# Graph attention with a layer norm: numerators summed head by head, denominator steps through PSUM, the last norm step on ScalarE

**Profile.** How to read it: one execution, slowest core, us unless ns; L and a number is a source line. 1 busy time by engine, 2 the same in 40 slices (tenths; PEclk the granted TensorE clock), 3 DMA queues, 4 the chain that set the end, 5 groups by cost and what they waited for, 6 DMA issues and landing times.

```text
span 2696.5 us, 57457 instructions
## 1 busy us (share of the span) xinstructions
PE 2585.8 (96%) x23910; PEld 1210.5 (45%) x23910; DVE 2219.1 (82%) x2157; ACT 2235.1 (83%) x2942; POOL 2239.2 (83%) x1064
## 2 busy tenths in 40 slices
PE   7979999999999999999999999999999999999996
PEld 6833333345443543535444454435444454445443
DVE  3377877888889889888888888898898889898886
ACT  2269999889887988889878998879878898789885
POOL 1058888989988898889988899889988899889984
PEclk9999999999999999999999999999999999999998
DMA  5333334434343434434434433433435343333431
GB/s 141 124 67 31 26 25 33 56 26 47 31 72 25 40 33 48 56 28 45 32 40 56 40 34 31 72 30 35 40 40 64 25 43 29 42 31 33 40 33 40
DMA packets 149731, 120.21 MB, mean 45 GB/s; under 512 B 5344, under 2 KB 137696, under 8 KB 149472
## 3 DMA queue, kind: packets, MB, share of 16 engines
q0 software_dynamic: 139776, 83.90, 34.9%
q1 hardware_dynamic: 9696, 32.64, 3.8%
HBM read 300.94 MB, written 16.91 MB: 118 GB/s over the span
## 4 chain that ended last, share of the span: by engine, by line
PE 72%; DVE 11%; ACT 10%; issue 6%; DMA 1%; SPq 0%; DVEq 0%; POOL 0%; ACTq 0%; POOLq 0%
PE psum L822 52%; ACT mask L420 8%; DVE e L701 7%; PE psum L858 5%; PE psum L748 4%; PE psum L841 3%; PE psum L863 3%; PE psum L778 2%; PE psum L784 2%; ACT W L407 1%; DVE z L679 1%; ACT adjT L369 1%; DVE t L624 1%; PE psum L755 0%; PE psum L878 0%
## 5 line engine op out<-in xcount | busy, mean ns | idle before, releaser
L701 DVE SCALAR_TENSOR_TENSOR e<-r,q,psum 128x1024 f32<-128x1024 f32 x1664 | 2014.6, 1273 | 361.1 <-ACT adjT L369 358.3
L420 ACT ACTIVATE mask<-e,negq 128x1024 uint8<-128x1024 f32 x1792 | 1921.6, 1148 | 278.8 <-PE psum L863 278.8
L822 PE MATMUL psum<-e,W 128*32 128x512 f32 x16384 | 2081.1, 595 | 65.5 <-DVE e L701 32.7
L822 PEld LDWEIGHTS psum<-e,W 128*32 128x32 f32 x16384 | 776.5, 110 | 1034.0 <-issue 632.8
L318 POOL TENSOR_SCALAR e<-r,q 128x1024 f32<-128x1024 f32 x384 | 1095.6, 2853 | 116.7 <-PE psum L841 105.6
L328 POOL TENSOR_TENSOR e<-e,adjT 128x1024 f32<-128x1024 f32 x384 | 922.3, 2402 | 31.0 <-ACT adjT L369 7.5
L858 PE MATMUL psum<-mask,wM 128*8 128x512 bf16 (+1 forms) x3584 | 467.4, 379 | 0.0
L282 POOL DMA_DIRECT2D adj<-in_adj x256 | 200.1, 782 | 149.1 <-PE psum L748 143.8
L863 PE MATMUL psum<-adjT,wA 128*30 128x512 fp8e4 x1024 | 270.1, 394 | 0.0
L858 PEld LDWEIGHTS psum<-mask,wM 128*8 128x8 bf16 (+1 forms) x3584 | 161.1, 88 | 164.5 <-issue 98.2
L369 ACT COPY adjT<-psum 128x512 f32<-128x512 f32 x256 | 137.7, 594 | 42.3 <-PE psum L748 42.3
(11 more groups left out here) (91 smaller groups left out, 512.7 us busy)
## 6 DMA issues: line engine op xcount, KB each, us to landing
adj<-in_adj POOLq DMA_DIRECT2D x256, 256.0 KB, 7.0
r<-r_rows SPq DMA_DIRECT2D x7, 2048.0 KB, 10.4
e<-in_x SPq DMA_DIRECT2D x16, 512.0 KB, 3.6
y_rows<-e POOLq DMA_DIRECT2D x16, 512.0 KB, 2.9
z<-y_rows POOLq DMA_DIRECT2D x16, 512.0 KB, 7.9
out<-z SPq DMA_DIRECT2D x16, 512.0 KB, 2.6
z<-in_L_gnn_weight SPq DMA_DIRECT2D x1, 256.0 KB, 2.7
sumT<-in_L_gnn_proj_w SPq DMA_DIRECT2D x1, 256.0 KB, 8.5
```

What stands on the lines that cost most here:

```text
L420: nc.scalar.activation(mask[:, S % 2 * H + h, :, 1], e[:, e_slot(S, h), :], ACT.Sign, bias=negq[:, s, h:h + 1]).then_inc(mask_ready, 1)
L701: nc.vector.scalar_tensor_tensor(e[:, e_slot(S, h), :], r[:, c % 2, h, :], q[:, s, h:h + 1], words[:, :, s % I], ALU.max, ALU.mult).then_i ...
L822: ins = nc.tensor.matmul(psum[h * DT:(h + 1) * DT, a * NK + k, :], W[:, s, h, k * DT:(k + 1) * DT], e[:, e_slot(S, h), a * HB:(a + 1) * HB ...
```

**Timings so far.**

| what | value |
|---|---|
| time, median of 3 runs (lowest to highest) | 2696.55 us (2695.76 to 2698.17) |
| time of the profiled execution | 2698.26 us |
| its span | 2696.5 us |
| TensorE busy | 2585.8 us, 96% |
| VectorE busy | 2219.1 us, 82% |
| ScalarE busy | 2235.1 us, 83% |
| GpSimd busy | 2239.2 us, 83% |
| chain that ended last, by engine | TensorE 72%, VectorE 11%, ScalarE 10% |
| scores on VectorE (L701), 1664 of them | 2014.6 us busy, 1273 ns each |
| masks on ScalarE (L420), 1792 of them | 1921.6 us busy, 1148 ns each |
| a ScalarE copy of 128x256 (L376) | 372 ns |
| weighting on ScalarE (L458), 448 of 128x32 | 86.1 us busy |

**Task.**

```python
support = (x @ weight).reshape(-1, H, D).transpose(1, 0, 2)
f1 = einsum('hnd,hd->hn', support, weight_u)[:, None, :]
f2 = einsum('hnd,hd->hn', support, weight_v)[:, :, None]
masked = leaky_relu(f1 + f2, 0.2) * adj
mask = masked != 0
m = max(where(mask, masked, -inf), axis=2)          # 0 where a row has none
e = where(mask, exp(masked - m), 0)
attn = e / e.sum(axis=2)                            # 0 where the sum is 0
out = einsum('hnm,hmd->hnd', attn, support).reshape(-1, H * D)
out = out + bias + x @ proj_w.T + proj_b
y = layernorm(x + out)
```

**Modification.** Numerators: the four column tiles of a bank now hold both halves of the rows and both 32-feature parts of one head, and a bank belongs to a head; TensorE waits for each head by itself and releases it after its four matmuls. At the end of a chunk the banks are copied one by one. The weighting takes 64 features of a head at once. Of the small arrays of the denominator steps most now lie in a PSUM bank, each step has an operand there or is a reduction, and there are 16 steps instead of 17. For all chunks but the last, the last step of the norm is an activation on ScalarE (scale `rstd`, bias `-mean * rstd`) instead of a step on VectorE. The additions of the residual and the statistics move to other tiles of the next chunk.

```diff
-        dn = sb("dn", [P, 4 * J, H], fp32)
-        dZ = sb("dZ", [P, 2 * J, H], fp32)
-        t1 = sb("t1", [P, H, 2 * J], fp32)
...
+        scratch = psum[:, TB, :]
+        dm = scratch[:, 0:64].rearrange("p (n g) -> p n g", g=4)
+        dZ = scratch[:, 96:128].rearrange("p (m h) -> p m h", h=H)
+        t1 = scratch[:, 160:192].rearrange("p (h m) -> p h m", h=H)
...
+        PIECES = H + 1
+        ROUNDS = 1 + H
...
-                act.wait_ge(half_summed, c + 1)
-                copy_banks(0, NK)
+                for h in range(H):
+                    act.wait_ge(e_used, ((c + 1) * MT - 1) * H + h + 1)
+                    copy_banks(h, h + 1)
                 act.wait_ge(e_used_last, (c + 1) * GC)
-                copy_banks(NK, 2 * NK)
...
-                for j in range(J):
-                    for h in range(half * 2, half * 2 + 2):
-                        ins = nc.scalar.activation(z[:, a, j, h * D + k * DT:h * D + (k + 1) * DT],
-                                                   psum[:, turn_bank(c, 1 + i), j * P + h * DT:j * P + (h + 1) * DT],
+                for j in range(half * J // 2, (half + 1) * J // 2):
+                    for a in range(2):
+                        ins = nc.scalar.activation(z[:, a, j, h * D:(h + 1) * D],
+                                                   psum[:, turn_bank(c, 1 + i), j * P + a * D:j * P + (a + 1) * D],
                                                    ACT.Copy, scale=rden[:, h, a * J + j:a * J + j + 1])
...
+            def normalise(c, a):
+                act.wait_ge(nmr_ready, c + 1)
+                for j in range(J):
+                    k = a * J + j
+                    ins = nc.scalar.activation(z[:, a, j, :], z[:, a, j, :], ACT.Identity, bias=nmr[:, k:k + 1],
+                                               scale=rstd[:, k:k + 1])
+                ins.then_inc(out_ready, 1)
...
-                if i == 14:
-                    ins = nc.vector.tensor_scalar(gtz[:, :, :], dif[:, :, :], 0.0, None, ALU.is_gt)
+                if i == 13:
+                    ins = nc.vector.tensor_scalar(gtz_sb[:, :, :], dif, 0.0, None, ALU.is_gt)
...
+            def shift(c):
+                dve.wait_ge(rstd_ready, c + 1)
+                nc.vector.scalar_tensor_tensor(nmr[:, :], mv[:, :, 0], -1.0, rstd[:, :], ALU.mult, ALU.mult).then_inc(nmr_ready, 1)
...
-                    if h < 2 and 53 <= s < 53 + J:
-                        normalise(c - 1, (s - 53) * 2 + h)
+                    if h == 0 and s == 52:
+                        shift(c - 1)
...
-            def numerators(c, s, a):
-                for k in range(NK):
-                    for h in range(H):
-                        S = c * MT + s
-                        if a == 0 and k == 0:
-                            if (S, h) in place:
-                                pe.wait_ge(e_ready, place[S, h] + 1)
-                            else:
-                                pe.wait_ge(e_ready_last, place_last[S] + 1)
-                        ins = nc.tensor.matmul(psum[h * DT:(h + 1) * DT, a * NK + k, :], W[:, s, h, k * DT:(k + 1) * DT],
+            def numerators(c, s, h):
+
+                S = c * MT + s
+                if (S, h) in place:
+                    pe.wait_ge(e_ready, place[S, h] + 1)
+                else:
+                    pe.wait_ge(e_ready_last, place_last[S] + 1)
+                for a in range(2):
+                    for k in range(NK):
+                        t = a * NK + k
+                        ins = nc.tensor.matmul(psum[t * DT:(t + 1) * DT, h, :], W[:, s, h, k * DT:(k + 1) * DT],
                                                e[:, e_slot(S, h), a * HB:(a + 1) * HB], start=(s == 0), stop=(s == MT - 1),
                                                skip_group_check=True)
-                        if a == 1 and k == NK - 1:
-                            ins.then_inc(e_used, 1)
-                        if a == 0 and k == NK - 1 and h == H - 1 and s == MT - 1:
-                            ins.then_inc(half_summed, 1)
+                ins.then_inc(e_used, 1)
...
-                    for a in range(2):
+                    for h in range(H):
                         if c and s == 0:
-                            pe.wait_ge(sumT_ready, (c - 1) * PIECES + a + 1)
-                        numerators(c, s, a)
+                            pe.wait_ge(sumT_ready, (c - 1) * PIECES + h + 1)
+                        numerators(c, s, h)
```

More of the change, by code:

```diff
@@ L88, in build @@
         mask_bf = sb("mask", [P, H + HM, NC], bf16)
-        sumT = sb("sumT", [P, 2 * NK + 1, HB], fp32)
+        sumT = sb("sumT", [P, H + 1, HB], fp32)
         z = sb("z", [P, 2, J, F], fp32)
@@ L101, in build @@
         rstd = sb("rstd", [P, 2 * J], fp32)
+        nmr = sb("nmr", [P, 2 * J], fp32)
         dall = sb("dall", [P, 4 * J, DT], fp32)
-        dm = sb("dm", [P, 4 * J, 4], fp32)
-        dn = sb("dn", [P, 4 * J, H], fp32)
-        dN = sb("dN", [P, 2 * J, H], fp32)
-        dZ = sb("dZ", [P, 2 * J, H], fp32)
+        dN_sb = sb("dN", [P, 2 * J, H], fp32)
         dE = sb("dE", [P, 2 * J, ER], fp32)
-        t1 = sb("t1", [P, H, 2 * J], fp32)
[L109 to L114, removed]
+        t2_sb = sb("t2", [P, H, 2 * J], fp32)
+        ez_sb = sb("ez", [P, H, 2 * J], fp32)
+        gtz_sb = sb("gtz", [P, H, 2 * J], fp32)
         rden = sb("rden", [P, H, 2 * J], fp32)
@@ L146, in build @@
         psum = ctx.enter_context(nc.psum_tensor("psum", [P, 8, HB], fp32))
-        DBANK, TB, XB = 2 * NK, 2 * NK + 1, 2 * NK + 2
+        DBANK, TB, XB = H, H + 1, H + 2
         words = psum[:, XB:XB + 2, :].rearrange("p b n -> p (b n)").bitcast(fp8).rearrange("p (n b) -> p n b", b=I)
-        PIECES = 3
-        ROUNDS = 1 + 2 * NK
+        scratch = psum[:, TB, :]
+        dm = scratch[:, 0:64].rearrange("p (n g) -> p n g", g=4)
+        dZ = scratch[:, 96:128].rearrange("p (m h) -> p m h", h=H)
+        t1 = scratch[:, 160:192].rearrange("p (h m) -> p h m", h=H)
+        den = scratch[:, 224:256].rearrange("p (h m) -> p h m", h=H)
+        ex = scratch[:, 256:288].rearrange("p (h m) -> p h m", h=H)
+        dif = scratch[:, 288:320].rearrange("p (h m) -> p h m", h=H)
+        pos = scratch[:, 320:352].rearrange("p (h m) -> p h m", h=H)
+        PIECES = H + 1
+        ROUNDS = 1 + H
         x_loaded = [sem(f"x_loaded{b}") for b in range(2)]
@@ L192, in build @@
         e_used_last = sem("e_used_last")
-        half_summed = sem("half_summed")
         masks_zero = sem("masks_zero")
@@ L203, in build @@
         den_part = sem("den_part")
+        nmr_ready = sem("nmr_ready")
         stats_ready = sem("stats_ready")
@@ L211, in build @@
         block = ctx.enter_context(nc.Block())
-        DEN_STEPS = 17
+        DEN_STEPS = 16
         NP = len(POOL_TILES)
@@ L297, in add_Y @@
             def add_Y(c, a):
-                pool.wait_ge(turn_taken, c * ROUNDS + 1 + NK * (a + 1))
+                pool.wait_ge(turn_taken, c * ROUNDS + 1 + (H if c < CH - 1 else H // 2 * (a + 1)))
                 pool.dma_start(z[:, a, :, :], y_in_v[c, a], accum_op=ALU.add).then_inc(y_added[a], 16)
@@ L351, in _ @@
                                 load_unit(u)
-                    if c and s in (25, 33):
-                        add_Y(c - 1, (s - 25) // 8)
+                    if c and s in (32, 36):
+                        add_Y(c - 1, (s - 32) // 4)
             for a in range(2):
@@ L448, in attend @@
             def attend(c, i, half):
-                a, k = i // NK, i % NK
+                h = i
                 if half == 0:
@@ L471, in rest @@
                     take_denominators(c)
-                for i in range(2 * NK):
+                for i in range(H):
                     for half in range(2):
@@ L477, in rest @@
                     deviation(c)
+                for a in range(2):
+                    if s == 53 + 4 * a:
+                        normalise(c, a)
             for c in range(CH):
@@ L602, in denominator_part @@
                         dve.wait_ge(turn_taken, c * ROUNDS)
-                    ins = nc.vector.tensor_reduce(dm[:, :, :], dall[:, :, ER:M2].rearrange("p n (g x) -> p n g x", x=PARTS),
+                    ins = nc.vector.tensor_reduce(dm, dall[:, :, ER:M2].rearrange("p n (g x) -> p n g x", x=PARTS),
                                                   AX.X, ALU.add)
@@ L607, in denominator_part @@
                 if i == 1:
-                    ins = nc.vector.tensor_reduce(dn[:, :, :], dall[:, :, M2:M2 + H * PARTS].rearrange("p n (h x) -> p n h x", x=PARTS),
+                    ins = nc.vector.tensor_reduce(dN_sb[:, :, :], dall[:, :, M2:M2 + H * PARTS].rearrange("p (x m) (h y) -> p m h x y", x=2, y=PARTS),
+                                                  AX.XY, ALU.add)
+                if i == 2:
+                    ins = nc.vector.tensor_reduce(dZ, dall[:, :, M2 + H * PARTS:M2 + AR].rearrange("p (x m) h -> p m h x", x=2),
@@ L609, in denominator_part @@
```

(67 more changed lines are left out.)

**Estimate beforehand.** TensorE was taken to bound most of the kernel; 7 x 11.5 = 80 us from VectorE's small work, plus 0 to 40 us for numerators head by head, led to 2612 us, 8 times in 10 between 2565 and 2662.

**Effect.** The kernel now needs 4.7% less time.

The changed kernel takes 2569.63 us (2568.34 to 2571.06) against 2697.36 us before, 127.7 us less: a ratio of 0.9526, 95% interval 0.951 to 0.9543. That is near the low end of the predicted range, and 43 us more gain than the predicted 84.6.

The account below looks back on a forecast made before the run.

Parts of the forecast that it names:

- VectorE's small work: Denominator steps and normalisation in four groups of each chunk: 6 us saved on the steps, 5.5 us on the norm, per chunk.
- in undisturbed groups TensorE hardly waits: Groups of four node tiles, 18.46 us each: the chain runs through TensorE alone, so numerators head by head gain little there.
- the new order: Numerators head by head: TensorE need not hold all four heads before it starts; counted at 0 to 40 us.
- sum of 80 us: Savings on denominator steps and normalisation together: 7 x 11.5 = 80 us over seven chunks.
- the early release: Numerators: buffers come free earlier when worked head by head; no size of its own, within the 0 to 40 us.
- the slow steps wait for GpSimd: VectorE's small SBUF to SBUF steps, 1994 ns against about 0.2 us, wait for GpSimd; steps with a PSUM operand do not.
- The norm on ScalarE: Norm groups: eight normalisations, 7.9 us, leave VectorE; ScalarE pays eight activations of about 0.37 us; 5.5 us a chunk kept.
- The way to a slower kernel: Four waits per step break TensorE's stream: 0.2 us in each of 512 steps, 102 us, ending near 2719 us; slower: 0.07.
- The end of the last chunk: End of the kernel's last chunk: changes by a microsecond or two.

**Why the prediction had the direction right and the gain too small.**

**The main cause of the outcome.** The change gains 127.7 us from two sources of similar size. TensorE starts each head by itself: with the old numerators and all else as changed the kernel took 2627.9 us, so this order is worth 58.3 us on top of the rest. VectorE's small work got out of the way (denominator steps in PSUM, last norm step on ScalarE, with the smaller edits that go with them): the same kernel with the old numerators lies 70.8 us below the kernel before (2698.7 us). With the order, but with the steps in SBUF and the last norm step on VectorE, the kernel took 2637.4 us, 61.3 us less. 61.3 + 70.8 = 132.1 us, a little more than the whole gain; both kernels keep the 16 denominator steps in place of 17 and the moved tiles of residual and statistics, so these may be counted twice.

**The step that failed: "in undisturbed groups TensorE hardly waits".** The prediction gave the new order 0 to 40 us, on the ground of these groups, and put nothing of it into its sum of 80 us. It measured 58.3 us on top of the rest. (A chunk is 1024 rows of the result, and it is summed in 16 groups of four node tiles. The nine groups between the denominator steps and the norm's last step stand for the undisturbed ones; of VectorE's small work they carry the statistics.) The chain of waits of the kernel before shows TensorE in these groups from end to end, and the matmul row of the numerators shows 65.5 us of idle time in the whole kernel. Both hide a stop that recurs: after the adjacency is turned, VectorE makes the four heads of the first tile in about 1.2 us each, and the old order took all four in its first round of matmuls, so the weight loads stood for 0.59 us in the group looked at. The waits view of the kernel before had it, in the row of the weight loads: in the nine undisturbed groups of one chunk they waited 7.0 us for scores, in 13 waits. With the old order and everything else changed it was still 7.3 us, and after the change 0.9 us. The nine groups went from 168.24 to 164.68 us. Against the old order they gained 3.84 us, which makes 27 us in seven chunks, within the 0 to 40. The rest lies where the prediction counted nothing for the order: the groups with denominator steps and the norm gained 1.39 and 3.15 us a chunk from it, 32 us in seven. How the norm groups gain from it is not shown. When TensorE was made to wait for all four heads again, with everything else as changed, the kernel took 2663.5 us, 93.8 us more; that is worse than with the old order (2627.9 us), whose first round starts the early heads. When only the release of the buffers was put back to one per tile, it took 2569.5 us, no difference: the prediction named the early release as a second gain, and there is none.

**VectorE's small work: mechanism right, and 80 us against 70.8 only because two errors nearly cancel.** With the old numerators the groups with denominator steps gave 63.75 - 56.03 = 7.72 us a chunk, 54 us in seven, where the prediction counted 6 us a chunk, 42 in all. The norm groups gave 61.74 - 59.06 = 2.68 us, 19 us in seven, where it counted 5.5 us a chunk, 38.5 in all. With the new order the terms are 38.2 us for the arrays in PSUM (put back into SBUF the changed kernel took 2607.8 us) and 29.4 us for the norm. So the total came close by luck. The reading that the slow steps wait for GpSimd holds for most of them: a step of 8 elements took 1.68 us in the middle of the kernel before and ended within 0.01 us of GpSimd's multiplication, the comparison of 1994 ns ended within 0.05 us of the next one, and the step of 8 elements took 166 ns at the end, where GpSimd makes no scores. The Trainium skill, on the page "SBUF — State Buffer", section "Who interferes with whom", says that an instruction of VectorE with two inputs in SBUF contends with one of GpSimd that reads SBUF, and that the ports which the two engines share are an exclusive lock. The trace agrees for the step of 8 elements, which has two inputs in SBUF: 1.68 us with GpSimd at work, 166 ns without.

**The norm on ScalarE: sized at 5.5 us a chunk, and gave 4.2.** With the last norm step back on VectorE the changed kernel took 2599.0 us, 29.4 us more, or 4.2 us in each of seven chunks; with the old numerators it was the 2.68 us above. The estimate left out that the move needs a new step on VectorE, the shift `-mean * rstd`. It has two inputs in SBUF and took 2.50 us for 8 numbers per partition. It falls into the first norm group, which still takes 19.48 us where the others take about 18; how much of that is the shift's no run shows. The eight activations keep ScalarE busy for 4.1 us a chunk, while the prediction allowed some 3 us (eight at 0.37).

**The way to a slower kernel did not come.** The fear was that four waits per tile in place of one break TensorE's stream. In the changed kernel the 32 matmul records of a group's first tile run in 3.82 us without a gap, where the kernel before needed 4.12 us. The finer waits let the matmuls begin sooner, and the later heads are ready when TensorE reaches them.

**The end of the last chunk** changed by 0.2 us, where the prediction allowed a microsecond or two: from the start of the last group's transpose to the end of the span it was 2696.5 - 2647.8 = 48.7 us before and 2569.3 - 2520.8 = 48.5 us after.

**What to carry to other kernels.**

When a consumer works through several products of one producer, let it use up the first before it asks for the second: the order of loops in which the first round touches all of them makes the slowest one a barrier. An engine at 96% with the chain of waits on it can still stop once per period; look for its waits in the row of its weight loads, and compare the period with that of the engine that feeds it. Small VectorE steps with all inputs in SBUF can cost ten times their own time beside a busy GpSimd (here 1.68 us against 166 ns), so give them an operand in PSUM, and count the new small steps that a move to another engine brings.

**What the runs showed of the hardware that was not expected.**

Which small step is slow is a matter of where it falls. The comparison that makes `gtz` took 1994 ns in the kernel before and 170 ns in the changed kernel with its arrays in SBUF again, while the addition that makes `den` took 678 ns and 1997 ns. So the rows of one kernel do not say which of the steps are the dear ones in another. The sum kept its size better: 12.1 us a chunk in the kernel before, in 17 steps, and 9.6 us in that kernel, in 16. Not every small step from SBUF is slow: the reduction that makes `dm` took 347 ns beside GpSimd's scores and 354 ns at the end without them.
